# Eight-core cross-attention stack: the first third of the first values moved ahead of the first query quarter

**Trace summary.** How to read it: one execution, slowest core, us unless ns; L and a number is a source line. 1 busy time by engine, 2 the same in 40 slices (tenths; PEclk the granted TensorE clock), 3 DMA queues, 4 the chain that set the end, 5 groups by cost and what they waited for, 6 DMA issues and landing times.

```text
span 211.6 us, 4204 instructions; the slowest of 8 cores (208.9 to 211.6 us)
## 1 busy us (share of the span) xinstructions
PE 201.6 (95%) x1479; PEld 186.2 (88%) x1479; DVE 145.9 (69%) x460; ACT 134.1 (63%) x337; POOL 92.6 (44%) x138
## 2 busy tenths in 40 slices
PE   7859999999999989999999999899999999999984
PEld 7448999999899989999999999899987799998972
DVE  0735786485987427576995986478899737879881
ACT  3266667656368165766688664756976745888870
POOL 2037238775206475174748660333300193442520
DMA  6999943540399810983205513000000000000000
GB/s 154 261 286 279 283 156 102 184 124 5 108 249 281 307 74 1 269 325 122 83 0 164 174 63 99 0 5 0 0 3 0 2 3 2 0 3 0 0 3 22
DMA packets 8260, 22.20 MB, mean 105 GB/s; under 512 B 848, under 2 KB 3776, under 8 KB 7856
## 3 DMA queue, kind: packets, MB, share of 16 engines
q1 hardware_dynamic: 8016, 21.89, 34.2%
q10 hardware_dynamic: 224, 0.04, 0.1%
HBM read 21.82 MB, written 0.11 MB: 104 GB/s over the span
## 4 chain that ended last, share of the span: by engine, by line
PE 73%; DMA 13%; DVE 5%; SPq 3%; ACT 2%; POOL 2%; issue 2%
PE bank L386 37%; PE bank L520 8%; DMA wk_raw<-in_wk 8%; PE bank L510 6%; PE bank L548 6%; PE bank L444 5%; DMA x_wq<-in_xT_wq 5%; PE bank L573 4%; PE bank L537 3%; POOL wv_lo L898 1%; DVE probs L774 1%; PE bank L501 1%; PE bank L469 1%; PE bank L408 1%; SPq L352 1%
## 5 line engine op out<-in xcount | busy, mean ns | idle before, releaser
L641 ACT ACTIVATE probs<-probs,neg_max 112x375 f32<-112x375 f32 x64 | 38.2, 600 | 15.6 <-DVE neg_max L774 15.6
L898 POOL TENSOR_TENSOR wk_lo<-wk_raw,wk_hi 128x256 fp32r<-128x256 f32 (+1 forms) x45 | 32.2, 747 | 34.6 <-ACT wk_hi L598 34.6
L898 POOL TENSOR_TENSOR wv_lo<-wv_raw,wv_hi 128x256 fp32r<-128x256 f32 (+1 forms) x46 | 33.6, 765 | 23.0 <-ACT wv_hi L598 23.0
L386 PE MATMUL bank<-wv_hi,ctxT_hi 128*125 128x256 f32 (+1 forms) x140 | 42.2, 301 | 0.0
L386 PE MATMUL bank<-wv_hi,ctxT_lo 128*125 128x256 f32 (+1 forms) x140 | 39.6, 283 | 0.0
L386 PE MATMUL bank<-wv_lo,ctxT_hi 128*125 128x256 f32 (+1 forms) x140 | 39.6, 283 | 0.0
L920 POOL TENSOR_TENSOR probs<-probs,row_inv 112x375 f32<-112x375 f32 x18 | 14.5, 812 | 41.7 <-DVE row_inv L780 41.7
L386 PE MATMUL bank<-ctxT_hi,wk_hi 128*128 128x376 f32 x92 | 32.2, 351 | 0.0
L386 PE MATMUL bank<-ctxT_lo,wk_hi 128*128 128x376 f32 x92 | 30.8, 335 | 0.0
L731 DVE TENSOR_TENSOR pT<-bank,pT 125x336 fp32r<-125x336 f32 x64 | 29.0, 499 | 2.5 <-ACT pT L598 2.3
L386 PE MATMUL bank<-ctxT_hi,wk_lo 128*128 128x376 f32 x92 | 30.6, 333 | 0.0
(11 more groups left out here) (99 smaller groups left out, 379.3 us busy)
## 6 DMA issues: line engine op xcount, KB each, us to landing
wv_raw<-in_wv SPq DMA_DIRECT2D x11, 512.0 KB, 5.6
wk_raw<-in_wk SPq DMA_DIRECT2D x11, 512.0 KB, 5.7
wo<-in_wo SPq DMA_DIRECT2D x3, 1024.0 KB, 12.6
x_wq<-in_wq SPq DMA_DIRECT2D x2, 1024.0 KB, 9.8
first<-in_ctxT_wk SPq DMA_DIRECT2D x4, 316.0 KB, 5.7
x_wq<-in_wq SPq DMA_DIRECT2D x1, 768.0 KB, 13.7
wv_raw<-in_wv_wide SPq DMA_DIRECT2D x1, 640.0 KB, 6.1
rows_in<-in_rows SPq DMA_DIRECT2D x1, 560.0 KB, 6.3
```

Of the source, the lines that this page charges most:

```text
L386: last = nc.tensor.matmul(dst, lhs(a, c), rhs(b, c), start=(i == 0), stop=(i == total - 1))
L641: nc.scalar.activation(probs[:, n % HELD, e, :], probs[:, n % HELD, e, :], ACT.Exp, bias=neg_max[:, n % HELD, e:e + 1], scale=-1.0, accum_ ...
L898: return nc.gpsimd.tensor_tensor(dst, raw, hi.bitcast(F32), ALU.subtract)
```

**Old kernel.**

| what | value |
|---|---|
| timed, median of 3 | 214.82 us |
| the profiled execution, its own time | 213.44 us |
| its longest core span (core 7) | 211.6 us |
| TensorE busy, core 7 | 201.6 us (95%) |
| VectorE / ScalarE / GpSimd busy | 145.9 / 134.1 / 92.6 us |
| TensorE busy in 11 to 14 us | 0.90 of 3.00 us |
| TensorE busy in 14 to 20 us | 5.96 of 6.00 us |
| TensorE busy in 20 to 30 / 30 to 40 / 40 to 50 us | 10.00 / 10.00 / 10.00 us |
| granted TensorE clock in all of these | 1.00 |
| wait of TensorE for the queries' input (L444), core 7 | 2.1 us, once |

**Task.**

```python
def layer(x, ctx, mask_A, mask_B, Wq, Wk, Wv, Wo, bo, tA, tB):   # 0, 1 and 3
    q, k, v = x @ Wq, ctx @ Wk, ctx @ Wv          # (112,1024) (375,1024) (375,1024), 16 heads of 64
    logits = einsum('bhqd,bhkd->bhqk', q, k) * 64 ** -0.5 + col_bias(mask_A, mask_B, tA, tB)
    out = einsum('bhqk,bhkd->bhqd', softmax(logits), v)
    return out @ Wo + bo + x
```

**Patch.** In the list of layer 0 one `f` moves ahead of `q0`. That `f` is the value piece of unit 0 with context rows 0 to 124. Its product on TensorE and its two evictions (ScalarE, then VectorE) go ahead of those of the first query quarter; banks, operands, waits and everything behind stay in their order.

```diff
 LAYERS = (
-    "B C v K b q0 k f f S0 S1 v E0 f N0 f N1 E1 T0 q1 f T1 q2 A0 k S2 E2 S3 N2 f O0 A1 v f N3 E3 f f T2 k f T3 f A2 k S4 "
+    "B C v K b f q0 k f S0 S1 v E0 f N0 f N1 E1 T0 q1 f T1 q2 A0 k S2 E2 S3 N2 f O0 A1 v f N3 E3 f f T2 k f T3 f A2 k S4 "
     "S5 X f E4 O1 N4 q3 A3 f v E5 N5 T4 f f T5 O2 A4 O3 S6 S7 E6 f E7 A5 N6 f N7 f T6 v f T7 A6 O4 k f O5 A7 f O6 O7 k R f "
     "Z f v",
```

**Predicted.** TensorE was taken to bound the kernel. The slowest core, 7, gains at most 0.9 us, cut to 0.5 us as another core takes its place: 214.82 - 0.5 = 214.3 us, range 213.5 to 215.3 us.

**After the run.** Run time went up by 0.74%.

The changed kernel takes 215.72 us against 214.80 us (medians of 20 runs each); the ratio is 1.0074, 95% interval 1.0043 to 1.0105. It is slower, by less than 2%, where a gain of 0.5 us was forecast.

A forecast was written before the change was run, and what follows sets the result against it.

The forecast's parts named there:

- TensorE bounds the kernel, and that a shift near the start carries through to the end: Whole kernel: TensorE does not idle from 16.92 us to 50 us on core 7, so early gains or losses reach the end.
- the value piece can start when kT_lo has read its bank, and the queries follow without a wait: Start of core 7: bank free at about 13.1 us, value piece starts 0.9 us earlier than the queries did, queries follow directly.
- the later eviction of the queries, and the next key weights' split behind it, is covered: ScalarE after the first queries: their eviction and the next key weights' split come later, hidden by the next value piece (estimate).
- on core 7 both end 0.9 us earlier: Core 7, taken as slowest: value piece and queries, ending at 16.92 us before, both end about 0.9 us earlier.
- the cores with an early input lose about the queries' length but are not the slowest: Core 3: both end about 1.0 us later, but its span is 208.9 us against 211.6 us on core 7.
- nothing but waits and durations matters: Whole sum, unstated: only waits and lengths of work were counted, with no work added or removed; no clock term.
- The other side that I named: Slowest core: if its queries' input lands early, it loses the full 1.0 us, giving 215.8 us; no separate chance given.

**Why the prediction was wrong.**

The main cause of the slowdown is an idle stretch of TensorE that the new order opens, and it costs twice. The value piece's bank is free only when VectorE has subtracted the low part of the first keys (kT_lo) out of it. So the piece starts 2.29 us after ScalarE begins to split the first values' weights, whenever these land, on all 8 cores. Before, the first queries (0.9 us of work, with a bank of their own) ran inside that wait. Now they stand behind the piece: the second query quarter starts 11.95 us behind the split in place of 11.1 us, some 0.85 us later on nearly every core. And the longer idle time makes TensorE's granted clock fall to 0.50 for some 3 us on 34% to 44% of the cores, where it was 4% to 15%. Each of the six such cores in two profiles of the changed kernel loses 1.65 us more, and the slowest core was one of them in all 24 runs of the changed kernel that are counted. Both parts are shown. With 6 idle-filling products and the order kept, 5 of 80 cores dropped their clock in place of 70 of 160, and the ratio to before, over the seven runs that have no drop, was 0.9974 in place of 1.0074; the median span at full clock stayed 0.9 us above before's. With the value piece in a bank that is free, and the order kept, the ratio was 0.9931, 211.67 us, and 2 of 80 cores dropped.

- **That TensorE bounds the kernel, and that a shift near the start carries through to the end.** Right: from the second query quarter to the end core 0 takes 187.2 us in both kernels, and 15 of 16 cores take 187.0 to 187.2 us.
- **That the value piece can start when kT_lo has read its bank, and the queries follow without a wait.** Right: it starts 2.29 us behind the split on all 8 cores, and the queries are on its heels (12.71 + 1.99 us, and 14.54 us, on core 3).
- **That the later eviction of the queries, and the next key weights' split behind it, is covered.** Right, where it was called an estimate: from the start of the value piece to the second query quarter core 3 takes 9.67 us after the change without a wait of TensorE, and moving that piece to another bank, with these evictions as late, made the kernel faster than before.
- **That on core 7 both end 0.9 us earlier.** This sum holds for the profile it was read from: counted from the split, the second query quarter of core 7 moved from 12.84 to 11.96 us. Core 7's span still rose from 211.6 to 212.5 us, since its weights landed 2.5 us later. And the sum isn't that of the kernel: the queries' input held up the work on 2 of 8 cores in that profile, on none of 8 when before was profiled again, and on 2 of 8 in the old order with its idle time filled.
- **That the cores with an early input lose about the queries' length but are not the slowest.** The loss was right (from the split to the second query quarter 11.08 us became 11.96 us on core 3), the second half was the step that failed. I took core 7 as the slowest core and its late input as the reason, and so forecast a gain of 0.5 us. Even in that profile 0.55 us of core 7's span was another wait, at 76.41 us, that no other core had. When before ran again, the slowest core was one with a clock drop in 26 of 34 runs. Which core lands its weights late changes from run to run, so a loss on most cores is one of the slowest core too: in runs without a drop the longest span was 210.5 us in before and 211.3 us with the value piece first and the idle time filled.
- **That nothing but waits and durations matters.** This term was missing: the clock wasn't in the sum at all; the profile of before showed 1.00 in every stretch that was read. With a drop on 15.4% of the cores, at least one of 8 has it with a chance of 1 - 0.846^8 = 0.74, and at 44% with 0.99, if the cores are independent (seen: 26 of 34 and 20 of 20 runs). That is an estimate, and it gives 0.85 us for the order and (0.99 - 0.74) x 1.65 = 0.4 us for the clock, 1.3 us of the 0.0074 x 214.8 = 1.6 us measured. On the second chip, from 2 of 56 to 11 of 32 cores, it gives 0.85 + (0.97 - 0.25) x 1.65 = 2.0 us of the 2.1 us that a ratio of 1.0098 is. It is rough: cores that dropped once are 2.2 us (changed kernel) and 2.6 us (before) above those at full clock in median span, more than 1.65 us, so the drops fall more often on cores that are late anyway.
- **The other side that I named: 215.8 us, if the queries' input is early on the slowest core too and it loses the full length of the queries.** The time came out at 215.72 us, above the range of 213.5 to 215.3 us. That the two numbers are so close is partly luck: of the 1.6 us by which the ratio moved, only 0.85 us is that mechanism, and about as much again goes with the clock.

The Trainium skill says on "TensorE: Matmul & The Clock Gate", in the section "HAM oscillation — how this bites in real kernels", that a wait of TensorE for a transfer can throttle it, so that the work behind the wait starts at the low clock. This case's traces agree that a wait can be followed by a low clock (in before, profiled again, 1.77 us for the queries' transfer, then 0.50 on core 3; in the changed kernel 3.74 us for the bank, then 0.50 on core 0). In this case the chip didn't do so each time, and the drop came behind the first products, not ahead of them: core 0 of the changed kernel starts its value piece at full clock.

What sets off a drop on a given core is open. In one profile of the changed kernel core 0 and core 3 both stood idle for 1.77 us ahead of the value piece, and only core 3 dropped. The length of this one wait doesn't decide it alone.

**What to carry to other kernels.**

Before moving a piece ahead in a list that all engines share, look up what frees its bank, and what in turn stands ahead of that. Here the piece's inputs were there, and its bank was held by an eviction behind an unrelated split; a bank of its own, or the eviction moved ahead of the split, turned 0.7% slower into 0.6% to 0.7% faster than before. What either does with the queries left first wasn't run. The Trainium skill says, on "Perfetto Trace Analysis", section "Matmuls", that independent groups of products should rotate through different PSUM banks, so that one is evicted while the next is computed; the run with the other bank agrees (211.67 us). And on 8 cores read every core, over more than one run: the slowest core of one profile is a draw, and an event on one core in seven already falls on the slowest core of most runs (26 of 34).

**What the runs showed of the hardware that I had not expected.**

- A granted clock of 0.50 comes behind the first products that follow a wait. On core 0 they started at 14.84 us at full clock, and the clock was 0.50 from 16.4 us to 19.6 us. Each of the seven drops seen in profiles cost 1.65 us, in either order of the work.
- 6 products of no use (1.60 us on TensorE) in the idle stretch took the drops from 70 of 160 cores to 5 of 80. They mostly ended before the bank was free (0.77 us of wait was left on core 3); one core of 8 was held back by 0.7 us.
- The rate of drops in the kernel before differed between the two chips that it ran on again: 42 of 272 cores and 2 of 56.
